# Eight left-over ids of the first layer on GpSimd in six of eight tiles

**Profile.** One profiled execution on the slowest core, in us unless ns is written; L12 is line 12 of the kernel. 1 busy time (PEld: TensorE's weight loads), 2 busy tenths in 40 slices (PEclk: granted clock), 3 DMA queues, 4 the chain that ended last, 5 costly groups with the idle time before them and its releaser, 6 DMA issues.

```text
span 140.2 us, 3418 instructions
## 1 busy us (share of the span) xinstructions
PE 133.7 (95%) x1508; PEld 107.4 (77%) x1508; DVE 112.2 (80%) x106; ACT 65.7 (47%) x142; POOL 24.4 (17%) x17
## 2 busy tenths in 40 slices
PE   5999799999899999999999999999999999999991
PEld 5899677878667887878878886788687876888870
DVE  2999999999999999799987999699969995010032
ACT  3488897671329505670538231950477053710210
POOL 2269999980000000000000000000000000000000
PEclk9999999999999999999999999999999999999999
DMA  3999992000000200010002000200020000200004
GB/s 72 369 314 319 353 369 101 0 5 0 0 0 5 96 0 5 25 71 0 0 0 96 0 0 5 91 5 0 0 91 5 0 0 5 91 0 5 0 2 181
DMA packets 7386, 9.39 MB, mean 67 GB/s; under 512 B 644, under 2 KB 6120, under 8 KB 7372
## 3 DMA queue, kind: packets, MB, share of 16 engines
q1 hardware_dynamic: 7228, 9.04, 19.6%
q10 hardware_dynamic: 144, 0.13, 0.3%
HBM read 6.61 MB, written 2.56 MB: 65 GB/s over the span
## 4 chain that ended last, share of the span: by engine, by line
PE 71%; DVE 5%; issue 0%
PE acc L380 44%; PE counts L363 14%; PE fin L412 11%; DVE hot L213 4%; PE acc L407 1%; PE counts L417 1%; DVE y L278 1%
## 5 line engine op out<-in xcount | busy, mean ns | idle before, releaser
L213 DVE TENSOR_TENSOR hot<-lows,digit_bank 100x4096 bf16<-100x4096 bf16 (+1 forms) x25 | 71.9, 2877 | 5.1 <-ACT highs L285 4.9
L380 PE MATMUL acc<-w_parts,bits 128*128 128x512 f32 x280 | 70.4, 399 | 0.0
L300 ACT ACTIVATE bits<-counts 128x440 fp32r<-128x440 f32 (+1 forms) x96 | 44.7, 546 | 53.2 <-PE counts L363 53.2
L380 PEld LDWEIGHTS acc<-w_parts,bits 128*128 128x128 f32 x280 | 50.2, 188 | 10.0 <-issue 0.4
L363 PEld LDWEIGHTS counts<-hot 100*128 100x128 bf16 x1024 | 28.7, 96 | 7.5 <-issue 5.1
L363 PE MATMUL counts<-hot 100*128 100x40 bf16 x1024 | 31.3, 180 | 0.8 <-DVE hot L213 0.6
L213 DVE TENSOR_TENSOR hot<-highs,digit_bank 100x1280 bf16<-100x1280 bf16 (+1 forms) x25 | 24.9, 998 | 0.0
L176 POOL TENSOR_TENSOR w_parts<-w_place,w_parts 128x1024 fp32r<-128x1024 f32 x10 | 23.5, 2393 | 5.9 <-ACT w_parts L292 5.9
L412 PE MATMUL fin<-w_s,hT 128*128 128x512 f32 (+1 forms) x56 | 16.4, 432 | 0.0
L225 DVE TENSOR_TENSOR h<-acc,h_high 128x256 f32<-128x256 f32 x8 | 3.3, 418 | 14.2 <-ACT h_high L309 14.2
L412 PEld LDWEIGHTS fin<-w_s,hT 128*128 128x128 f32 x56 | 9.3, 190 | 6.4 <-issue 5.8
(11 more groups left out here) (28 smaller groups left out, 24.4 us busy)
## 6 DMA issues: line engine op xcount, KB each, us to landing
w_place<-w SPq DMA_DIRECT2D x10, 512.0 KB, 9.8
out<-y SPq DMA_DIRECT2D x7, 312.5 KB, 2.5
w_s<-w SPq DMA_DIRECT2D x1, 625.0 KB, 8.3
ids_i<-ids SPq DMA_DIRECT2D x1, 350.0 KB
b_s<-b SPq DMA_DIRECT2D x1, 312.5 KB, 7.6
out<-y ACTq DMA_DIRECT2D x1, 128.0 KB, 2.2
out<-y SPq DMA_DIRECT2D x1, 128.0 KB, 2.1
out<-y SPq DMA_DIRECT2D x1, 56.5 KB, 2.2
```

What stands on the lines that cost most here:

```text
L213: last = nc.vector.tensor_tensor(hot[:, lo:hi, at:at + width].rearrange("m b (v w) -> m b v w", w=2), digits[:, rows, :].unsqueeze(2).broa ...
L300: nc.scalar.activation(bits[:, t % 2, :, lo:hi], counts[:, step % COUNT_SLOTS, 0:(hi - lo) * HI].rearrange("p (b k) -> p k b", k=HI), ACT. ...
L380: last = nc.tensor.matmul(acc[:, half * BANK:(half + 1) * BANK], bits[:, half, k, :], w_parts[:, k].rearrange("p x d -> p (x d)"), start=( ...
```

**Starting point.**

- time, median of 3 runs: 141.91 us (141.85 to 142.06)
- the profiled execution's own time: 141.98 us
- its span in the profile: 140.2 us
- TensorE matmul busy: 133.7 us, 95% of the span
- TensorE weight load busy: 107.4 us, 77%
- VectorE busy: 112.2 us, 80%
- ScalarE busy: 65.7 us, 47%
- GpSimd busy: 24.4 us, 17%, all of it before 32 us

**Reference program.**

```python
B, M, N, D, C = (1024, 100, 5000, 256, 625)
bipr = jnp.zeros((b, n + 1), jnp.float32)
bipr = bipr.at[jnp.arange(b)[:, None], x].set(1.0)
bipr = bipr[:, :-1]
h = bipr @ W1.T + b1
return h @ W2.T + b2
```

**Change tried.** In tiles 1 to 6 TensorE takes 39 steps of the first layer. For the eight ids of the fortieth digit, SyncE stores their 8x128 bits in DRAM, reads them back turned to 128 rows x 8, and GpSimd multiplies each of eight weight rows (loaded once, broadcast to 128 partitions) by its bit column and sums them: eight multiplications and seven additions of 128x256, each waiting for the one before. One more GpSimd addition puts the sum on h_high, and VectorE's add_halves waits for that in place of h_high alone. The four bursts of every tile stand one step sooner in the first layer.

```diff
@@ -32,7 +32,11 @@
 WHOLE_CHUNKS = [9]
 
 
-HI_BEFORE = [20, 27, 31, 35]
+HI_BEFORE = [19, 26, 30, 34]
+
+
+LEFT = N_IDS - (HI - 1) * LO
+LEFT_TILES = range(1, TILES - 1)
 WARM_UP = 14
 KEEP_WARM = 8
 
@@ -79,9 +83,15 @@
         b2_s = sb("b2_s", [P, CLASSES], f32)
         ident = sb("ident", [P, P], f32)
         h_high = sb("h_high", [TILE, D], f32)
+        w_left = sb("w_left", [TILE, LEFT, D], f32)
+        left_bits = sb("left_bits", [TILE, 2, LEFT], f32)
+        left_term = sb("left_term", [TILE, D], f32)
+        left_sum = sb("left_sum", [TILE, D], f32)
         h = sb("h", [TILE, D], f32)
         hT = sb("hT", [P, 2, D_HALVES, TILE], f32)
         y = sb("y", [TILE, 2, CLASSES], f32)
+
+        left_dram = nc.dram_tensor("left_dram", (LEFT, TILE), f32).ap()
 
         counts = ctx.enter_context(nc.psum_tensor("counts", [P, COUNT_SLOTS, BANK], f32))
 
@@ -115,6 +125,12 @@
         bits_ready = sem("bits_ready")
         acc_ready = sem("acc_ready")
         h_high_ready = sem("h_high_ready")
+        w_left_landed = sem("w_left_landed")
+        left_stored = sem("left_stored")
+        left_landed = [sem(f"left_landed{half}") for half in range(2)]
+        left_chain = sem("left_chain")
+        left_summed = sem("left_summed")
+        left_added = sem("left_added")
         h_ready = sem("h_ready")
         hT_in_psum = sem("hT_in_psum")
         hT_half_ready = sem("hT_half_ready")
@@ -148,12 +164,36 @@
             sp.dma_start(b1_s[:, :], b1).then_inc(small_landed, 16)
             sp.dma_start(b2_s[:, :], b2.broadcast_to([P, CLASSES])).then_inc(small_landed, 16)
 
+            for n in range(0, LEFT, 2):
+                if n == 0:
+                    sp.wait_ge(small_landed, 3 * 16)
+                else:
+                    sp.wait_ge(w_left_landed, n // 2 * 16)
+                sp.dma_start(w_left[:, n:n + 2, :], w1[n:n + 2, HI - 1:HI, :].rearrange("l o d -> o l d")
+                             .broadcast_to([TILE, 2, D])).then_inc(w_left_landed, 16)
+
+            def turn_left_bits(t):
+
+                sp.wait_ge(bits_ready, (t + 1) * COUNT_STEPS)
+                sp.dma_start(left_dram[:, :], bits[0:LEFT, t % 2, HI - 1, :].bitcast(f32))\
+                    .then_inc(left_stored, 16)
+                sp.wait_ge(left_stored, 16 * (LEFT_TILES.index(t) + 1))
+                if t - 2 in LEFT_TILES:
+                    sp.wait_ge(left_summed, LEFT_TILES.index(t - 2) + 1)
+                sp.dma_start(left_bits[:, t % 2, :], left_dram.rearrange("l b -> b l"), allow_slow_non_contiguous=True)\
+                    .then_inc(left_landed[t % 2], 16)
+
+                sp.wait_ge(left_landed[t % 2], 16 * (LEFT_TILES.index(t) // 2 + 1))
+
             def store(t, lo=0, hi=CLASSES):
                 sp.dma_start(out[rows_of(t), lo:hi], y[:, t % 2, lo:hi]).then_inc(y_stored[t % 2], 16)
 
+            turn_left_bits(1)
             for t in range(TILES - 1):
                 sp.wait_ge(y_ready, t + 1)
                 store(t)
+                if t + 2 in LEFT_TILES:
+                    turn_left_bits(t + 2)
             for n in (0, 2):
                 sp.wait_ge(y_ready, TILES + n)
                 store(TILES - 1, *LAST_PIECES[n])
@@ -181,6 +221,40 @@
             pool.wait_ge(lows_first, 1)
             for c in range(CHUNKS):
                 split_low(c)
+
+
+            LEFT_LINKS = 2 * (LEFT - 1)
+
+            def sum_left(t):
+                links = LEFT_LINKS * LEFT_TILES.index(t)
+                pool.wait_ge(left_landed[t % 2], 16 * ((LEFT_TILES.index(t)) // 2 + 1))
+                if links > 0:
+                    pool.wait_ge(left_added, LEFT_TILES.index(t))
+                for n in range(LEFT):
+                    term = left_sum if n == 0 else left_term
+                    if n > 1:
+                        pool.wait_ge(left_chain, links + 2 * n - 1)
+                    last = nc.gpsimd.tensor_scalar(term[:, :], w_left[:, n, :], left_bits[:, t % 2, n:n + 1], None,
+                                                   ALU.mult)
+                    if n == LEFT - 1:
+                        last.then_inc(left_summed, 1)
+                        pool.wait_ge(left_summed, LEFT_TILES.index(t) + 1)
+                    else:
+                        last.then_inc(left_chain, 1)
+                        pool.wait_ge(left_chain, links + (1 if n == 0 else 2 * n))
+                    if n > 0:
+                        nc.gpsimd.tensor_tensor(left_sum[:, :], left_sum[:, :], left_term[:, :], ALU.add)\
+                            .then_inc(left_chain, 1)
+
+            def add_left(t):
+                pool.wait_ge(h_high_ready, t + 1)
+                pool.wait_ge(left_chain, LEFT_LINKS * (LEFT_TILES.index(t) + 1))
+                nc.gpsimd.tensor_tensor(h_high[:, :], h_high[:, :], left_sum[:, :], ALU.add).then_inc(left_added, 1)
+
+            pool.wait_ge(w_left_landed, LEFT // 2 * 16)
+            for t in LEFT_TILES:
+                sum_left(t)
+                add_left(t)
 
         @block.vector
         def _(dve):
@@ -219,7 +293,10 @@
 
             def add_halves(t):
                 half = t % 2
-                dve.wait_ge(h_high_ready, t + 1)
+                if t in LEFT_TILES:
+                    dve.wait_ge(left_added, LEFT_TILES.index(t) + 1)
+                else:
+                    dve.wait_ge(h_high_ready, t + 1)
                 if t > 0:
                     dve.wait_ge(hT_in_psum, t)
                 nc.vector.tensor_tensor(h[:, :], acc[:, half * BANK + D:half * BANK + 2 * D], h_high[:, :], ALU.add)\
@@ -297,6 +374,8 @@
                 act.wait_ge(counted, t * COUNT_STEPS + step + 1)
                 if step == 0 and t >= 2:
                     act.wait_ge(acc_ready, t - 1)
+                    if t - 2 in LEFT_TILES:
+                        act.wait_ge(left_landed[t % 2], 16 * (LEFT_TILES.index(t - 2) // 2 + 1))
                 nc.scalar.activation(
                     bits[:, t % 2, :, lo:hi],
                     counts[:, step % COUNT_SLOTS, 0:(hi - lo) * HI].rearrange("p (b k) -> p k b", k=HI),
@@ -370,16 +449,17 @@
 
             def first_layer(t, lo, hi):
                 half = t % 2
+                end = HI - 1 if t in LEFT_TILES else HI
                 if lo == 0:
                     pe.wait_ge(bits_ready, (t + 1) * COUNT_STEPS)
                     if t >= 2:
                         pe.wait_ge(h_ready, t - 1)
-                for k in range(lo, hi):
+                for k in range(lo, min(hi, end)):
                     if t == 1 and k % CHUNK_HI == 0:
                         pe.wait_ge(w_low_ready, k // CHUNK_HI + 1)
                     last = nc.tensor.matmul(acc[:, half * BANK:(half + 1) * BANK], bits[:, half, k, :],
                                             w_parts[:, k].rearrange("p x d -> p (x d)"),
-                                            start=(k == 0), stop=(k == HI - 1))
+                                            start=(k == 0), stop=(k == end - 1))
                 if hi == HI:
                     last.then_inc(acc_ready, 1)
```

**Outcome.** Slower: a run takes 5.2% more time than it did.

The changed kernel took 150.59 us (median of 4 executions, 148.66 to 152.21) beside 141.95 us before. The ratio is 1.0524, 95% interval 1.0495 to 1.0553. It compares the two shorter executions (148.66 and 150.16 us) with those of before; the other two lie over 1.5% above the fastest, and the profile is of the 152.21 us one, span 150.4 us, so it shows a larger loss than the ratio does. The change was forecast to win 1.16 us and lost about 7.4 (0.0524 x 141.95).

What follows compares the result with a forecast made beforehand. TensorE's matmuls were taken to bound the touched stretch; five dropped steps of 0.231 us gave 141.91 - 1.16 = 140.75, say 140.8 us, GpSimd's added work fitting beside it. Range 140.3 to 144.5 us.

Steps and rivals of the forecast that it cites:

- Five dropped steps of 0.231 us are worth 1.16 us: First layer on TensorE, tiles 2 to 6: one 0.231 us step fewer in each of five tiles, 1.16 us won.
- the step dropped in tile 1 gives nothing: TensorE, tile 1: the burst after the first run waits for VectorE's one-hot block anyway, 0.83 us, so nothing is won.
- From ready bits to the last addition 18.3 us, inside 19.0: Beside TensorE: store 2.5, turned read 4.5, fifteen operations 10.5, last addition 0.8; 18.3 us within 19.0 (77.8 to 96.8).
- The store: SyncE's store of a tile's bits to DRAM, priced at 2.5 us like the output's store.
- the turned read: Reading 1024 single elements back turned from DRAM; no row had a price, estimated 4.5 us.
- the fifteen operations: GpSimd's 128x256 operations: a quarter of 2.39 us is 0.60, with a wait 0.7 each, 10.5 us together.
- the 1.4 us that were free: VectorE's block behind the addition of the halves ended at 72.41, TensorE took it at 73.83: 1.4 us delay free.
- The way to a slower time: Read and sums take 4 us more, bursts wait, about half returns in each of five tiles: 148.9 us; slower 0.29.
- half of 3.3 us in each of five tiles: In the slower case the addition is 3.3 us late; two tiles in flight, so about half returns per tile.

**Why the prediction was wrong.**

The main cause: the eight weight rows are loaded in four transfers, each waiting for the one before, and they end at 44.6 us, while tile 1's bits are ready at 31.7. SyncE, busy with the waits, issues tile 1's store only at 40.26 us; GpSimd's sum starts at 47.49, where it starts at 35.18 with no loads, and TensorE stands 9.93 us. Of those 12.3 us the weights alone are 9.4 (to 44.6); the other 2.9 are store and read, which stood behind the waits on SyncE. With the loads left out, GpSimd multiplying rows that already stood in its memory, and all else as changed, the kernel took 140.45 us (0.9911 of before); with tile 1 kept whole on TensorE and the loads left in, 140.77 us (0.9940). The changed kernel itself took 150.59 us (1.0524 of before).

Point by point:

- *Five dropped steps of 0.231 us are worth 1.16 us.* Held. Without the loads the gain was 0.0089 x 141.73 = 1.26 us (interval 1.0 to 1.5). The stretch of one tile went from 15.13 to 14.91 us. That the step dropped in tile 1 gives nothing held too: with no loads the wait ahead of tile 1's burst grew from 0.83 to 1.05 us, about the 0.231 us of that step.
- *From ready bits to the last addition 18.3 us, inside 19.0.* The sum held (18.45 us in tile 3 of the changed kernel), but by luck: its errors cancel. The store was priced at 2.5 us and took 1.2; the turned read, a term that no run had shown, was put at 4.5 and landed in 2.3 (median); the fifteen operations were estimated at 10.5 us and took 13.9. With no loads VectorE waited 0.5 to 0.8 us in tiles 2 to 5, within the 1.4 us that were free; in the changed kernel it waited 0.6 to 0.8 us in tiles 2 to 4, 1.5 in tile 5 and 7.9 in tile 6 (5.3 before), and behind tile 1 TensorE waited for it in none of them.
- *The failed step: the sum was made once, for a steady tile, and taken for all six.* It began at "its bits are ready" and had no term for what else the first sum needs: the weight rows themselves, and a SyncE that is free to issue the store. The diff had both, four loads in a row and tile 1's store behind them in SyncE's program. The rows of before left the size open. At the 2.5 us of an output store four loads from 24.4 us on end at 34.4, in time for a sum that by the prediction's own store and read (31.6 + 2.5 + 4.5) starts at 38.6; at the 7.6 us in which the second bias landed, 312.5 KB repeated to all partitions, they end at 54.8, though a load of 1 KB beside it, behind the same other loads, took 7.6 us as well. At the 4.7 to 6.0 us measured they ended at 44.6.
- *The way to a slower time: read and sums 4 us too long, a stall in each of five tiles, 148.9 us.* The size was near by luck, as the mechanism was another. The stall came once, in tile 1: 9.65 us on TensorE's chain, and 1.61 us more until the clock, fallen to 1.2 GHz in the hole, was back at 2.4. With tile 1 kept whole the next tile did not stall (VectorE waited 0.47 us). The terms of that way, 8 us less 1.2 on 141.91, give 148.7, or 149.0 with half of 3.3 us in each of five tiles; and the range, up to 144.5, left this way out, though a slower time had a chance of 0.29.

One thing is open in part: how the 4.7 to 6.0 us of a load divide into a share that goes with its bytes and one that does not. In a row the four took 20.2 us for 1 MB, issued together 13.8; the first of those landed after 5.4 us and the others 2.8 us apart on average. So an estimate from these landings is 2.8 us a load for the bytes and 2 to 3 us that each load paid again by waiting for the one before. The 6.4 us that the waits cost are not the whole loss: issued together in the same place, the loads still ended at 38.8 us, and TensorE stood 2.27 us. The Trainium skill's page "DMA: Bandwidth & Descriptors" (section "Anatomy of one DMA — SWDGE (gpsimd) path") has a fit of 2.0 us and a share that grows with the bytes, by which a load of 256 KB is an estimated 2.6 us. It is for transfers that GpSimd issues; these, issued by SyncE and repeating two rows to each of 128 partitions, took about twice that, and the measurement decides.

**What to carry to other kernels.**

A helper engine's chain is summed for its first use as well as for a steady one: list everything that the first use needs (its constants, the queue that issues its transfers, the program order on that engine) and take the latest. One-time loads chained by waits cost their full length at the one place where nothing hides them (here 20.2 us in a row, 14 together), and they hold up whatever stands behind them on the issuing engine. Where a kernel gains in every tile and loses once, the busy row in slices shows it at a glance: here the single hole came from the setup, not from the loop.

**What the runs showed of the hardware.**

GpSimd multiplied 128x256 values by a column in 926 ns, longer than its addition of two 128x256 operands in 735 ns. The Trainium skill's "GPSIMD Engine Reference" (section "Engine selection") calls it about twice slower than VectorE in elementwise operations of two inputs, and roughly at line rate in those of one. The first is near this trace: 735 ns beside the 424 ns of VectorE's addition of the same shape. For the second, the multiplication, with one tile and one column of scalars, was the slower of the two here, and the measurement decides. Its operations on two tiles do not scale down with the columns either: a subtraction of 1024 columns took 2381 ns, a quarter of which is 595, against 735 for the addition of 256.

A turned read of 1024 single four-byte elements landed in 2.1 to 3.1 us (median 2.3), about as long as a store of 312 KB (2.5 us). The store of 4 KB took 1.2 us from its issue to that of the read that waits for it, 2.7 right behind an output store, and 4.0 to 5.1 us with the weight loads in flight.
